# Projections spread evenly over the segments, large loads in pieces timed between the maxima's trips, and wq in one load

## What was changed

Query projections 8 to 17, the turned outputs and the output projections get other unit numbers. The constants LOAD_STEPS give the steps (modulo 8) at which large loads may be issued; wo, b1, ln_g and ln_b are cut in four pieces each and begin at step 14 instead of 62; w2's pieces and w1's last four are issued at other steps; the loaded keys come in three groups instead of two. At the start wq comes in one load instead of two, two more TensorE products are put in ahead of the transposes, and the reciprocal deviation of row tile 1 is also computed before the last gather is issued.

```diff
-W1_LOAD_AT, W1_LOAD_STEPS = 2, 3
-LATER_AT = 62
+LOAD_STEPS = (6, 7, 0, 1)
+W1_LATE_STEPS = (0, 1, 7, 8)
+LATER_FROM, LATER_PIECES = 14, 4
...
+def chunk_of(n):
+    return slice(n * INNER // LATER_PIECES, (n + 1) * INNER // LATER_PIECES)
...
+W2_LOAD_STEPS = [next(k for k in range(step + 1, STEPS) if k % TB in LOAD_STEPS) for step in CLIP_STEPS[0]]
+LATE_LOADS = 3 * LATER_PIECES + 1
...
-LOADED_GROUPS = [(2, 4), (4, KV_HEADS)]
+LOADED_GROUPS = [(2, 4), (4, 6), (6, KV_HEADS)]
...
-         [(19 + 16 * (i // 2) + 4 * (i % 2), "query", 8 + i) for i in range(10)] + [(91, "turned", 0), (95, "turned", 1)] + \
-         [(99 + 4 * i, "out", i) for i in range(HT * DC)]
+         [(n, "query", 8 + i) for i, n in enumerate((19, 23, 31, 39, 47, 51, 55, 63, 71, 79))] + \
+         [(83, "turned", 0), (87, "turned", 1)] + \
+         [(n, "out", i) for i, n in enumerate((91, 95, 99, 103, 107, 111, 119, 127))]
...
-WARM_UP = 4
+WARM_UP = 6
+RSTD_EARLY = 2
...
             sp.dma_start(wk, rows_of(A.wk)).then_inc(S.proj_w[0], 16)
-            sp.dma_start(wq[:, :, 0:P], rows_of(A.wq)[:, :, 0:P]).then_inc(S.proj_w[1], 16)
...
             sp.wait_ge(S.gather[WEIGHTS_AFTER], 16)
-            sp.dma_start(wq[:, :, P:], rows_of(A.wq)[:, :, P:]).then_inc(S.proj_w[3], 16)
+            sp.dma_start(wq[:], rows_of(A.wq)).then_inc(S.proj_w[1], 16)
...
-                elif s == 1:
-                    load_keys(1)
+                elif s in (1, 3):
+                    load_keys(1 + s // 2)
...
                 if t == TB - 1:
-                    rstd_x(0)
+                    for early in range(RSTD_EARLY):
+                        rstd_x(early)
...
-            for t in range(1, TB):
+            for t in range(RSTD_EARLY, TB):
...
-            later = [(M.wo[:], rows_of(A.wo))] + [(dst[:], src.partition_broadcast(P)) for dst, src in (
-                (M.b1, A.b1), (M.ln_g, A.ln_g), (M.ln_b, A.ln_b), (M.b2, A.b2))]
+            later = [(M.wo[:, c, :], rows_of(A.wo)[:, c, :]) for c in range(DC)]
+            for dst, src in ((M.b1, A.b1), (M.ln_g, A.ln_g), (M.ln_b, A.ln_b)):
+                later += [(dst[:, piece], src[piece].partition_broadcast(P)) for piece in map(chunk_of, range(LATER_PIECES))]
+            later.append((M.b2[:], A.b2.partition_broadcast(P)))
+            later_steps = [k for k in range(LATER_FROM, STEPS) if k % TB in LOAD_STEPS][:len(later)]
...
-                later_piece, rest = divmod(k - W1_LOAD_AT, W1_LOAD_STEPS)
-                if rest == 0 and 0 <= later_piece < W_LOADS - W1_EARLY:
-                    if later_piece == 0:
+                if k in W1_LATE_STEPS:
+                    if k == W1_LATE_STEPS[0]:
                         pool.wait_ge(S.v_ps, TB)
                     pool.wait_ge(S.s2, 2 * k)
-                    load_piece(0, W1_ORDER[W1_EARLY + later_piece])
-                if k >= LATER_AT and (k - LATER_AT) % TB == 0 and (k - LATER_AT) // TB < len(later):
-                    dst, src = later[(k - LATER_AT) // TB]
+                    load_piece(0, W1_ORDER[W1_EARLY + W1_LATE_STEPS.index(k)])
+                if k in later_steps:
+                    piece = later_steps.index(k)
+                    dst, src = later[piece]
                     pool.wait_ge(S.s2, 2 * k)
-                    pool.dma_start(dst, src).then_inc(S.wo_ld if dst is later[0][0] else S.late, 16)
+                    pool.dma_start(dst, src).then_inc(S.wo_ld if piece < DC else S.late, 16)
...
-                for w, c in weights_at(k - 1, CLIP_STEPS):
-
+                if k in W2_LOAD_STEPS:
+                    c = W2_LOAD_STEPS.index(k)
                     pool.wait_ge(S.clipped[0], c + 1)
                     load_piece(1, W1_ORDER[c])
```

More of the change, by code:

```diff
@@ L188, in attention_semaphores @@
     S.row = sem("ids_row_in_psum")
-    S.proj_w = [sem(f"{n}_loaded") for n in ("wk", "first_wq", "wv", "other_wq")]
+    S.proj_w = [sem(f"{n}_loaded") for n in ("wk", "wq", "wv")]
     S.wo_ld = sem("wo_loaded")
@@ L231, in attention_semaphores @@
     S.next_placed = sem("next_keys_placed")
-    S.k_load = [sem("first_keys_loaded"), sem("other_keys_loaded")]
+    S.k_load = [sem(f"keys_loaded{n}") for n in range(len(LOADED_GROUPS))]
     S.q_load = [[sem(f"queries_loaded{m}_{half}") for half in range(QH)] for m in range(QM)]
@@ L637, in _ @@
                                        ALU.add).then_inc(S.rounded, 1)
-                for w, c in weights_at(k - 1, CLIP_STEPS):
+                if k in W2_LOAD_STEPS:
+                    c = W2_LOAD_STEPS.index(k)
                     pool.wait_ge(S.clipped[0], c + 1)
                     load_piece(1, W1_ORDER[c])
-            pool.wait_ge(S.late, 4 * 16)
+            pool.wait_ge(S.late, LATE_LOADS * 16)
             for kind, t in stages(FFN_POOL):
@@ L728, in square_queries @@
             def square_queries():
-                for n in (1, 3):
-                    dve.wait_ge(S.proj_w[n], 16)
+                dve.wait_ge(S.proj_w[1], 16)
                 for c in range(DC):
@@ L816, in _ @@
                     dve.reciprocal(col(w_scale, w), col(w_mean, w)).then_inc(S.mean, 1)
-            dve.wait_ge(S.late, 4 * 16)
+            dve.wait_ge(S.late, LATE_LOADS * 16)
             for kind, t in stages(FFN_VECTOR):
@@ L1051, in project_early @@
                 if i == 0:
-                    pe.wait_ge(S.wo_ld, 16)
+                    pe.wait_ge(S.wo_ld, DC * 16)
                 for c in range(DC):
```

## The computation

```python
# token embedding with a sparse update
h = W.at[token_indices].add(delta)[x]                       # 4 x 1024 rows of 512
# attention: 32 heads of 16, 8 key/value heads
n = layernorm(h)
q, k, v = n @ Wq, n @ Wk, n @ Wv                            # k, v repeated 4 times
h = h + (softmax(q @ k.T * HEAD_DIM ** -0.5) @ v) @ Wo
# feed-forward, inner size 2048, 8-bit activations and ternary weights
u = gelu(silu(bitlinear158(layernorm(h), w1, b1)))
h = h + bitlinear158(layer_norm(u, ln_g, ln_b), w2, b2)
# bitlinear158: act_quant(rms_norm(x)) @ weight_quant(w).T + b
# weight_quant needs mean(abs(w)) of the whole weight first
```

## Where the time went without the edit

| what | value |
| --- | --- |
| measured time, three runs | 330.39 us (326.52 to 333.04) |
| profiled execution's own time | 326.08 us |
| span of its slowest core (core 5) | 324.3 us, the cores 317.4 to 324.3 |
| PE busy | 286.5 us, 88% |
| DVE (VectorE) busy | 262.9 us, 81% |
| ACT (ScalarE) busy | 251.0 us, 77% |
| POOL (GpSimd) busy | 95.7 us, 30% |
| chain that ended last | PE 63%, ACT 11%, DVE 10%, DMA 7%, issue 5% |
| DMA | 23.32 MB, mean 72 GB/s |

### Its profile

One profiled execution on the slowest core, in us unless ns is written; L12 is line 12 of the kernel. 1 busy time (PEld: TensorE's weight loads), 2 busy tenths in 40 slices (PEclk: granted clock), 3 DMA queues, 4 the chain that ended last, 5 costly groups with the idle time before them and its releaser, 6 DMA issues.

```text
span 324.3 us, 6218 instructions; the slowest of 8 cores (317.4 to 324.3 us)
## 1 busy us (share of the span) xinstructions
PE 286.5 (88%) x2260; PEld 128.7 (40%) x2260; DVE 262.9 (81%) x400; ACT 251.0 (77%) x466; POOL 95.7 (30%) x176
## 2 busy tenths in 40 slices
PE   4977999989999999899999999999997988444995
PEld 4366756433332242332333334334333433131562
DVE  4775589879898989979898888898767689999950
ACT  3373564889888999899999889788894989996522
POOL 6858020111175020011111111166710065255010
PEclk9998999999999999999999999999998999965999
DMA  4996541483002121105346421000000000000011
GB/s 95 177 186 171 172 119 26 115 210 119 15 27 90 68 88 30 70 24 183 111 152 209 141 93 35 3 3 0 4 3 1 0 0 3 0 0 0 2 66 65
DMA packets 15063, 23.32 MB, mean 72 GB/s; under 512 B 3416, under 2 KB 10424, under 8 KB 14648
## 3 DMA queue, kind: packets, MB, share of 16 engines
q0 software_dynamic: 3728, 14.94, 16.0%
q1 hardware_dynamic: 11304, 7.97, 8.8%
HBM read 19.50 MB, written 3.34 MB: 70 GB/s over the span
## 4 chain that ended last, share of the span: by engine, by line
PE 63%; ACT 11%; DVE 10%; DMA 7%; issue 5%; POOL 2%; ACTq 0%; SPq 0%; DVEq 0%; POOLq 0%
PE banks L1169 17%; PE banks L1137 17%; PE banks L1008 5%; PE banks L1649 4%; PE banks L1153 4%; ACT probs L915 3%; PE banks L1054 2%; DMA attn<-in_W,idx 2%; DMA wq_sb<-in_wq 2%; DVE unit_max L761 2%; PE banks L1391 2%; PE banks L1408 2%; PE banks L999 2%; DVE work L1490 2%; PE banks L1179 1%
## 5 line engine op out<-in xcount | busy, mean ns | idle before, releaser
L761 DVE TENSOR_REDUCE unit_max<-banks 128x1 f32<-128x1024 f32 x128 | 150.4, 1218 | 21.2 <-PE banks L1137 20.5
L915 ACT ACTIVATE probs<-banks 128x512 f32<-128x512 f32 x256 | 138.3, 605 | 12.1 <-PE banks L1153 10.0
L1153 PE MATMUL banks<-q,k 50*128 50x512 f16 x256 | 81.2, 383 | 4.5 <-ACT probs L915 3.0
L1169 PE MATMUL banks<-probs,v 128*32 128x256 f32 x1024 | 81.6, 391 | 0.7 <-ACT o L921 0.7
L1137 PE MATMUL banks<-k,q 48*128 48x512 f16 x256 | 79.5, 382 | 0.9 <-DVE unit_max L761 0.8
L1169 PEld LDWEIGHTS banks<-probs,v 128*32 128x32 f32 x1024 | 20.3, 108 | 41.5 <-ACT probs L915 24.7
L1137 PEld LDWEIGHTS banks<-k,q 48*128 48x128 f16 x256 | 15.5, 94 | 46.2 <-issue 30.2
L1153 PEld LDWEIGHTS banks<-q,k 50*128 50x128 f16 x256 | 18.8, 93 | 19.8 <-ACT probs L915 13.5
L636 POOL TENSOR_SCALAR work<-work,w_scale 128x1024 f32<-128x1024 f32 x16 | 17.7, 1116 | 16.2 <-DVE w_scale L816 12.5
L603 POOL CAST w2q<-start 128x128 f16<-128x128 f32 x14 | 4.0, 289 | 53.3 <-ACT start L873 53.3
L1008 PE MATMUL banks<-x_own_t,wq_sb 128*128 128x128 f32 x128 | 19.2, 295 | 0.1
(11 more groups left out here) (187 smaller groups left out, 410.1 us busy)
## 6 DMA issues: line engine op xcount, KB each, us to landing
work<-in_w1t POOLq DMA_DIRECT2D x8, 512.0 KB, 5.7
work<-in_w2t POOLq DMA_DIRECT2D x8, 512.0 KB, 4.6
q_dram<-w2q SPq DMA_DIRECT2D x24, 64.0 KB
q<-q_dram SPq DMA_DIRECT2D x14, 96.0 KB
wo_sb<-in_wo POOLq DMA_DIRECT2D x1, 1024.0 KB, 8.1
b_sb<-in_b POOLq DMA_DIRECT2D x1, 1024.0 KB, 7.0
ln_g_sb<-in_ln_g POOLq DMA_DIRECT2D x1, 1024.0 KB, 5.8
ln_b_sb<-in_ln_b POOLq DMA_DIRECT2D x1, 1024.0 KB, 6.8
```

The source lines that it names most:

```text
L761: dve.tensor_reduce(unit_max[:, s % 2, c:c + 1], banks[:, bank:bank + 2, :], AXY, ALU.max).then_inc(S.s1_read, 1)
L915: act.activation(probs[:, k % SLOTS, x], score_bank(use_at["item", k, x]), ACT.Exp).then_inc(S.exp, 1)
L1153: pe.matmul(score_bank(use), k6[rows, g, kt * P:(kt + 1) * P], q6[rows, half, g * TILE_HEADS:(g + 1) * TILE_HEADS, :], start=True, stop=Tr ...
L1169: last = pe.matmul(banks[j * VW:(j + 1) * VW, PV_BANK, 0:HQ], v[:, kt, g, :], probs[:, k % SLOTS, x, jt, :], start=(kt == 0), stop=(kt == ...
```

## Timing with the edit

Change in run time: +1.8%.

| | kernel before | kernel after |
| --- | --- | --- |
| median, 10 runs each | 329.01 us | 332.83 us |
| lowest to highest | 325.44 to 342.36 us | 329.95 to 336.23 us |
| ratio | | 1.0175, 95% interval 1.0115 to 1.0236 |
| profiled execution's own time | 326.08 us | 331.65 us |
| span of the slowest core | 324.3 us (core 5) | 329.9 us (core 4) |

The forecast was 327.7 us, with 331.5 us as its upper end: the time went the other way.

The account below looks back on a forecast made before the run. TensorE and VectorE were taken to bind together from 52 to 230 us, VectorE's maxima pacing segments with nothing beside them. Terms -0.5 - 0.5 - 2.2 + 0.5 = -2.7 us gave 327.7 us, range 323.5 to 331.5.

Parts of the forecast that it names:

- The trips hardly bind: Segments: TensorE waited once, 1.1 us, for the maxima's store and load back; about half credited, 0.5 us off.
- another 0.5 us for the slower repetitions: Maxima's trips: 0.5 us more off, guessing that such waits may be longer in slower repetitions of the kernel before.
- its way to the slower side: Seventeen pieces pile onto w2's loads; four trips bind 1 us each, wq 2 us late: about 333 us; over 2% slower 0.03.
- Spreading the work beside the units: Segments: eight of them change from two or no projections to one, 0.27 us off each, 2.2 us off.
- The start: Before the segments: wq's second load grows by a third but begins earlier, last gather about 1 us later; 0.5 us more.
- the two warming products: At the start: two more TensorE products fill idle time, counted as 0.

## Review

### Why the prediction was wrong

**The measured outcome and its main cause.** The change made the kernel slower by 1.75% (1.15 to 2.36%). The main cause is that it lengthens TensorE's waits at two places, and that its granted clock is halved behind them. One place is the start, where it waits for wq and for products that need wq's statistics: with wq in one load, more warming products and an earlier reciprocal deviation, put alone into the kernel before, the ratio was 1.0103 (1.0037 to 1.0169). The other is the trips of the maxima, late beside the large loads: with the start put back and the new loads kept, it was 1.0105 (1.0053 to 1.0158). With the new start kept and all large loads as before, it was 1.0193 (1.0082 to 1.0304, four runs): putting the loads back alone did not help. With the old start and the pieces of wo, b1, ln_g, ln_b and b2 issued from step 62 instead of 14, and all the rest of the change kept, it was 0.9946 (0.9916 to 0.9975): the loss is gone. The two do not add up; my reading is that the time is that of the slowest of eight cores and either cause is enough to make one core late. How the loss at the start comes about is only in part shown: its first trips are 1.8 us later on the mean, 0.5% of the time, and its profiled execution also had late trips (see what stays open).

**"The trips hardly bind": true of the kernel before, wrong for the kernel after.** A trip is the store of a segment's maxima to DRAM and their load back, which TensorE needs before the segment's scores. The prediction saw one wait of 1.1 us, credited half of it as a gain and guessed another 0.5 us for the slower repetitions; it named the heaping of pieces on w2's loads as its way to the slower side, and priced it at 1 us for each of four trips. The mechanism was right, and the step that failed is its price and its chance, since it was left outside the sum and, at about 333 us, outside the range: one trip near 98 us, whose store and load took 4.1 and 5.75 us beside 1.75 MB of loads, cost its core 6.7 us, of which 2.9 us were the wait and the rest a stretch of about 9 us at half clock. The prediction priced a late trip by its wait alone. And it read the risk from one core: the fifteen intervals between trips, 175.4 us on the mean of the cores before, sum to 178.1 us on the mean after, but to 183.2 us on the core that set the time. With the same pieces issued from step 62 on, no interval that began after 75 us was longer on one core than on the others.

**Spreading the work beside the units: forecast 2.2 us less, measured nothing.** By an interval is meant the time from one trip of the maxima to the next, and by a job one projection or turned output that TensorE does in it beside the units. The prediction took an interval with one projection as slightly longer than an empty one and much shorter than one with two. With the new places of this work alone the ratio was 0.9989 (0.9935 to 1.0042), and on undisturbed cores the fifteen intervals sum to 174.9 to 175.0 us against 174.7. The step that failed is that only the eight intervals whose number of jobs changes were priced, and the others were put at nothing. Those eight did become shorter, from 93.0 to 91.0 us, but the other seven became longer, from 81.7 to 83.9 us, the longest step from 11.42 to 12.48 us in one that has two jobs before and after. What holds these is open. ScalarE, which the prediction left out, was busy 18.7 of 20 us between 150 and 170 us, above VectorE's 18.0, and where one projection was taken away eight exponentials ran back to back in 4.66 us, 1.17 us for each step beside VectorE's 1.22 for each of its maxima. But over all fifteen intervals ScalarE and VectorE are level (154.7 and 154.4 us before), and TensorE is busy 169.1 of 174.7 us, and 170.0 of 175.0 with its work moved.

**The start: forecast 0.5 us more, measured about 1.8 us later first trips.** The term was built on bytes: wq's later load grows by a third, put at up to 1.5 us (a third of its 7.33 us would be 2.4), less an earlier begin. On the chains of the slowest cores wq took 7.36 us against 7.33, and its statistics begin 0.6 us later on the mean of the cores; so the 0.5 us for that part came out near, by working that did not hold. The step that failed is that nothing was put behind it, and the two warming products were counted as nothing: from the statistics to the first trip it takes 1.2 us longer. What was missed is the order on TensorE: the first query product used to need only a small, early strip of wq and now needs all of it, and soon after it come the products of the squares, which need the statistics of wq. Four cores of eight now wait for wq (none before), all wait for the squares, 2.2 us on the mean against 1.3, and the granted clock was halved somewhere between 28 and 34 us on seven cores (two before). Neither part does this alone: with the warming products and the early reciprocal deviation the ratio was 1.0025 (0.9976 to 1.0074), and with them or with wq in one load the first trips were at 49.3 and 49.6 us, with the half clock there on two cores. In the kernels with the whole new start the first trips were at 50.9 to 52.0 us, in those with the old one or a part of the new at 49.2 to 49.8.

**What stays open.** With wq in one load alone the kernel took 330.66 us (ratio 1.0170, 1.0094 to 1.0245), while the first trips stayed at 49.6 us. Its loss sat in late trips near 60 to 90 us in the one execution that was looked at, with the loads of the kernel before, and the whole new start alone showed such trips too (four cores with an interval of 15.0 to 17.5 us). Whether the start makes them likelier is not shown, only suspected: with the old start and only the work beside the units moved, one core of the profiled execution had such a trip as well, with an interval of 17.2 us for 11.05, and the kernel before itself one of 13.8 us for 11.27. Telling it would take the intervals of many executions of each kernel; another alignment of the eight cores' loads is a guess. It also stays open which of the kept parts gives the half per cent; a guess is the new steps of w1's pieces, since with them and without the early pieces no wait for a trip was over 1.7 us, and none of 16 cores had an interval over 13 us that began between 58 and 90 us, against 13 of 48 in the six profiled kernels with the old steps.

### What to carry to other kernels

A short transfer that TensorE waits for has a deadline, and a late one costs more than its wait: look at the granted clock behind each wait, and price it with the stretch at half clock. When work is moved, price the stretches that keep theirs as well: they took back all that was gained. Where the time is that of the slowest of several cores, read the waits of all cores, and fear changes that make a rare event likelier, even if the mean moves little. Before work is spread to fill one engine's gaps, check every engine's busy share in that stretch. See what a first user needs before a load is merged into a bigger one.

### What the hardware showed that I had not expected

- A store of 8 KB and its load back took 4.1 and 5.75 us beside large loads, while the unhindered store let the load be issued 1.9 us later. Both are small transfers.
- A wait of 2.9 us for DMA was followed by about 9 us at half the granted clock, although TensorE was busy again at once (4.55 of 5 us between 108 and 113 us at 0.50, 5.00 of 5 between 113 and 118 at 0.54). A wait of 2.1 us, in the kernel with the new start and the old loads, was followed by over 6 us at half clock as well.
- A half clock does not always cost time: the kernel before had it between 18 and 23 us on three cores, and two of these took as little as any core from wq's statistics to the first trip (24.7 us); after the change seven cores had it at 28 to 34 us, where it went with a loss of 1.6 us: from wq's statistics to the first trip it is 24.7 us on most cores without it there and 26.3 us on most with it, in both kernels.
- Undisturbed intervals between trips agree within 0.05 us from core to core, and from kernel to kernel where the places of the work beside the units are the same, so two placings can be compared from one core of each. The same kind and number of jobs is not enough: an interval with two output projections took 11.63 us in one placing and 11.97 in the other.
